# A masked attention layer and a graph layer: the low parts of the value rows of tiles 8 to 31 made by GpSimd

## The diff under test

The low parts of chunks 2 to 4 (tiles 8 to 31) are made by GpSimd in two passes: `xfull` times the scale into `work`, then `work` minus the high part into `xaug`. The vector engine keeps chunks 0 and 1. The passes stand between the casts that GpSimd issues. ScalarE makes the high part of the last chunk one pair earlier (9 in place of 10). The waits of the mask loads that overwrite `work` and `x`, and of TensorE on the low parts, name the new semaphores.

```diff
--- before.py
+++ after.py
@@ -45,6 +45,7 @@
     MP = 4
     FIRST = [(0, 1), (1, 1), (2, 2), (4, 2), (6, 2), (8, 2), (10, 2), (12, 2), (14, 2), (16, 2)]
 
+    XV = 2
     XPART = [(0, 4), (4, 8), (8, 16), (16, 24), (24, 32)]
     EPRE = 2.0 ** 5
     ECAST = 2.0 ** 10
@@ -155,6 +156,8 @@
         xs_step = sem("xs_step")
         x_hi = sem("x_hi")
         x_lo = sem("x_lo")
+        xs_done_p = sem("xs_done_p")
+        x_lo_p = sem("x_lo_p")
         u_done = sem("u_done")
         rn_scaled = sem("rn_scaled")
         u_done_a = sem("u_done_a")
@@ -239,7 +242,7 @@
         def u_bank(g):
             return 4 + g % 4
 
-        XAUG_AT = (0, 2, 4, 7, 10)
+        XAUG_AT = (0, 2, 4, 7, 9)
 
         LAG0 = LAG + 1
 
@@ -284,8 +287,10 @@
             def load_mask(b, cs=range(MP)):
                 if b == NB - 2:
                     sp.wait_ge(uT_filled, UG)
+                    sp.wait_ge(x_lo_p, len(XPART) - XV)
                 if b == NB - 1:
-                    sp.wait_ge(x_lo, len(XPART))
+                    sp.wait_ge(x_lo, XV)
+                    sp.wait_ge(x_lo_p, len(XPART) - XV)
                     sp.wait_ge(chain, 5 * (XB - 1) + 3)
                 for c in cs:
                     sp.wait_ge(piece_cast[c], 16 * b)
@@ -396,6 +401,19 @@
                     last = nc.gpsimd.tensor_scalar(work[:, t, :], xfull[:, t, :], rn[:, t:t + 1], USC, ALU.mult, ALU.mult)
                 last.then_inc(u_done_p, 1)
 
+            def xaug_scale_p(c):
+                ts = slice(*XPART[c])
+                pool.wait_ge(xs_step, 5)
+                pool.wait_ge(uT_filled, XPART[c][1] // 4)
+                nc.gpsimd.tensor_scalar(work[:, ts, :], xfull[:, ts, :], col(C_XS), 1.0, ALU.mult, ALU.mult).then_inc(xs_done_p, 1)
+
+            def xaug_lo_p(c):
+                ts = slice(*XPART[c])
+                pool.wait_ge(xs_done_p, c - XV + 1)
+                pool.wait_ge(x_hi, c + 1)
+                nc.gpsimd.tensor_tensor(xaug[:, ts, D + 1:XC], work[:, ts, :], xaug[:, ts, 0:D],
+                                        ALU.subtract).then_inc(x_lo_p, 1)
+
             pool.wait_ge(x_head, 16)
             cast_first(0)
             inverse_norms(0)
@@ -406,8 +424,18 @@
             inverse_norms(3)
             cast_first(3)
             unit_rows_p(NC - 1)
-            for f in range(4, len(FIRST)):
-                cast_first(f)
+            cast_first(4)
+            xaug_scale_p(2)
+            cast_first(5)
+            cast_first(6)
+            xaug_lo_p(2)
+            cast_first(7)
+            xaug_scale_p(3)
+            cast_first(8)
+            xaug_lo_p(3)
+            cast_first(9)
+            xaug_scale_p(4)
+            xaug_lo_p(4)
             for k in range(MP, 2 * MP + 2):
                 cast(k)
             def power(done, o, n):
@@ -799,7 +827,7 @@
                     mask_pair(0, m)
                     if tiny and m == 0:
                         uT_lo_part(2)
-                    if m in XAUG_AT:
+                    if m in XAUG_AT[:XV]:
                         xaug_lo(XAUG_AT.index(m))
                     if m == 1:
                         uT_lo_part(3)
@@ -1021,8 +1049,10 @@
 
             def weigh_first(m):
                 for c, (t, _) in enumerate(XPART):
-                    if t == 2 * m:
+                    if t == 2 * m and c < XV:
                         pe.wait_ge(x_lo, c + 1)
+                    elif t == 2 * m:
+                        pe.wait_ge(x_lo_p, c - XV + 1)
                 weigh(m, m)
 
             for m in range(NP):
```

## The computation

```python
norm2 = jnp.linalg.norm(x, axis=1, keepdims=True)
cos = beta[0] * (x @ x.T) / (norm2 @ norm2.T + 1e-07)
masked = cos + (1.0 - adj) * -1000000000.0
P = jax.nn.softmax(masked, axis=1)
x = _layernorm(x + P @ x, axis=-1)
x = _layernorm(x + jnp.matmul(adj, jnp.matmul(x, weight)), axis=-1)
```

## The kernel as it stood

| | before |
|---|---|
| time, median of 3 (lowest to highest) | 483.36 us (483.09 to 487.58) |
| span of the profiled execution, first to last instruction | 481.0 us |
| TensorE matmul busy | 468.9 us, 97% |
| VectorE busy | 382.1 us, 79% |
| ScalarE busy | 319.5 us, 66% |
| GpSimd busy | 60.3 us, 13% |
| chain that ended last | TensorE 90%, VectorE 4%, DMA 4% |

### Its profile

One profiled execution on the slowest core, in us unless ns is written; L12 is line 12 of the kernel. 1 busy time (PEld: TensorE's weight loads), 2 busy tenths in 40 slices (PEclk: granted clock), 3 DMA queues, 4 the chain that ended last, 5 costly groups with the idle time before them and its releaser, 6 DMA issues.

```text
span 481.0 us, 8977 instructions
## 1 busy us (share of the span) xinstructions
PE 468.9 (97%) x3551; PEld 308.1 (64%) x3551; DVE 382.1 (79%) x600; ACT 319.5 (66%) x375; POOL 60.3 (13%) x75
## 2 busy tenths in 40 slices
PE   7889999999999999999999999999999999999995
PEld 7556676766767676666767676676764444444484
DVE  4899999999999999999999999999974043221363
ACT  5989887989798898979888897988862000000000
POOL 5811010110110020020102002000100000000011
PEclk9999999999999999999999999999999999999998
DMA  8999999999999999979995997950052000111102
GB/s 199 93 119 116 120 108 110 108 127 180 92 129 152 113 120 147 112 99 94 159 159 45 152 105 116 94 123 22 0 175 75 15 23 24 43 44 45 44 24 65
DMA packets 101530, 46.78 MB, mean 97 GB/s; under 512 B 69376, under 2 KB 98944, under 8 KB 101504
## 3 DMA queue, kind: packets, MB, share of 16 engines
q0 software_dynamic: 20064, 16.78, 42.8%
q1 hardware_dynamic: 81152, 29.63, 30.9%
q10 hardware_dynamic: 288, 0.07, 0.1%
HBM read 73.99 MB, written 22.81 MB: 201 GB/s over the span
## 4 chain that ended last, share of the span: by engine, by line
PE 90%; DVE 4%; DMA 4%; issue 1%; POOL 0%; POOLq 0%; SPq 0%; DVEq 0%
PE psum L1002 23%; PE psum L1062 22%; PE psum L1006 12%; PE psum L981 11%; PE psum L980 11%; PE psum L979 11%; DVE E L715 1%; DMA adjT<-adj_bytes 1%; DMA adjT<-in_x 1%; DMA adj_bytes<-in_adj 1%; DVE el L723 1%; PE psum L1078 1%; DMA uT<-x_parts 1%; DVE uT L595 1%; DVE xaug L787 1%
## 5 line engine op out<-in xcount | busy, mean ns | idle before, releaser
L1002 PE MATMUL psum<-xaug,eh 128*128 128x257 f16 x1024 | 184.7, 274 | 2.1 <-DVE uT L595 1.6
L473 ACT ACTIVATE E<-psum,sc 128x1024 f32<-128x1024 f32 x128 | 154.4, 1206 | 36.5 <-PE psum L981 35.5
L1006 PE MATMUL psum<-xaug,el 128*128 128x129 f16 x1024 | 175.7, 221 | 0.0
L715 DVE SCALAR_TENSOR_TENSOR E<-E,adjT 128x1024 f32<-128x1024 f32 x128 | 156.1, 1219 | 10.0 <-ACT E L473 9.1
L723 DVE SCALAR_TENSOR_TENSOR el<-E,eh 128x1024 f16<-128x1024 f32 x128 | 155.7, 1217 | 0.0
L482 ACT ACTIVATE eh<-E 128x1024 f16<-128x1024 f32 x128 | 134.6, 1051 | 3.8 <-DVE E L715 3.4
L1002 PEld LDWEIGHTS psum<-xaug,eh 128*128 128x128 f16 x1024 | 99.4, 98 | 28.5 <-DVE el L723 2.2
L1062 PE MATMUL psum<-adjT,uT 128*128 128x512 fp8e4 (+1 forms) x576 | 112.3, 355 | 0.5 <-DMA uT<-x_parts 0.5
L1006 PEld LDWEIGHTS psum<-xaug,el 128*128 128x128 f16 x1024 | 100.3, 98 | 14.0
L979 PE MATMUL psum<-uT 128*128 (+1 forms) x256 | 97.1, 379 | 0.0
L980 PE MATMUL psum<-uT 128*128 (+1 forms) x256 | 97.0, 379 | 0.0
(11 more groups left out here) (83 smaller groups left out, 187.2 us busy)
## 6 DMA issues: line engine op xcount, KB each, us to landing
adj_bytes<-in_adj POOLq DMA_DIRECT2D x27, 512.0 KB, 11.4
adj_bytes<-in_adj POOLq DMA_DIRECT2D x9, 256.0 KB, 7.1
x_rows<-x SPq DMA_DIRECT2D x8, 256.0 KB, 3.3
E<-x_rows SPq DMA_DIRECT2D x8, 256.0 KB, 3.0
out<-E SPq DMA_DIRECT2D x16, 128.0 KB, 2.2
x_parts<-x1p SPq DMA_DIRECT2D x7, 256.0 KB, 4.1
adjT<-in_x SPq DMA_DIRECT2D x3, 512.0 KB, 6.8
uT<-x_parts SPq DMA_DIRECT2D x2, 512.0 KB, 5.6
```

Of the source, the lines that this page charges most:

```text
L473: nc.scalar.activation(E[:, m % RING, :, :], S[m % 2], ACT.Exp, bias=col(C_BB), scale=col(C_BS)).then_inc(e_done, 1)
L715: nc.vector.scalar_tensor_tensor(out=e, in0=e, scalar=EPRE, in1=mask_bytes(b, m), op0=ALU.mult, op1=ALU.min).then_inc(masked, 1)
L1002: return nc.tensor.matmul(O[t][:, 0:XC], eh[:, s, a, cols], xaug[:, j, :], start=start, stop=stop)
L1006: return nc.tensor.matmul(O[t][:, 0:D + 1], el[:, s, a, cols], xaug[:, j, 0:D + 1], start=False, stop=False)
```

## A guess before measuring

The prediction took TensorE to bound this stretch and subtracted only the stretched pair's 0.46 us: 483.36 - 0.46 = 482.9 us, with late casts covered by slack. The range was 481.8 to 484.3 us.

## Timing with the edit

Run time went up by 1.8%.

| | before | after |
|---|---|---|
| time, median (lowest to highest) | 483.36 us (482.75 to 487.58) | 492.40 us (491.77 to 493.78) |
| ratio, 95% interval | | 1.0182 (1.0144 to 1.022) |
| profiled execution: time, span | span 481.0 us | 493.78 us, span 492.0 us |
| GpSimd busy | 60.3 us | 81.8 us |
| VectorE busy | 382.1 us | 380.7 us |

Both have five executions. The kernel became slower by about 9 us, where a gain of half a microsecond was forecast. The timeline of GpSimd after shows the first oddity. Between the casts of the mask (L391) it holds the new passes (L408 the scaling, L414 the difference).

What follows compares the result with a forecast made beforehand.

Steps and rivals of the forecast that it cites:

- What bounds the stretch: TensorE bounds the stretch, needing 2.64 us from one pair of score tiles to the next where nothing holds it up.
- the gain of 0.46 us: Only the stretched pair from 32.82 to 35.92 us lies on the path to the end: 3.10 - 2.64 = 0.46 us.
- What a GpSimd pass takes: Each of six added GpSimd passes of 1024 elements a partition: at most 8 x 362 ns = 2.9 us.
- the value rows themselves are ready several pairs before TensorE weighs with them: GpSimd's low parts of the value rows were claimed ready several pairs before TensorE's use; no time was added for them.
- The 3.84 us taken off the vector engine: Three vector engine passes of 1.28 us are removed; the two behind the stretched pair give back next to nothing.
- The way to slower: GpSimd passes take 8 us, the block's last casts come some 10 us late, TensorE stands about 3.5 us: 486.9 us.
- perhaps 1 us: Lateness of a mask cast behind the GpSimd passes, against slack of 5.5 us at the mask of tile pair 12.

## Review

### Why the prediction was wrong

The main cause of the 9 us is that the GpSimd passes and the vector engine's instructions with two SBUF inputs shut each other out, in a stretch where the vector engine has no pause. It shows in two ways. In the changed kernel the first difference (tiles 8 to 15) takes 13.96 us where 2.06 us were measured for it alone; TensorE idles 7.46 us for its result, and the granted clock falls to about half, which costs 2.85 us more until it is back. And where a pass does get in at once, the vector instruction behind it takes 3.09 us in place of 1.21, so GpSimd's work is charged to the vector engine all the same. With the passes kept, their results unused and the vector engine making all low parts itself, the kernel was still slower than before by a ratio of 1.0161.

- **What bounds the stretch, and the gain of 0.46 us.** The prediction said that TensorE needs 2.64 us for a pair, that one pair took 3.10 us, and that the change would give back the difference. It did: that pair took 2.64 us after the change. The gain was the right size and lost in what followed.
- **What a GpSimd pass takes.** The prediction scaled 362 ns for 128 elements to at most 2.9 us. Alone the difference takes 2.06 us and the scaling 1.12 us, so the size was on the safe side. But this is the length of a pass that meets no vector instruction with two SBUF inputs.
- **The step that failed: "the value rows themselves are ready several pairs before TensorE weighs with them", with the passes at "at most" 2.9 us.** The first difference began at 30.99 us and TensorE wanted its rows at 37.54 us, 6.55 us or two and a half pairs later. A pass of 2.9 us fits into that; this one took 13.96 us. The step took GpSimd's idle time for time in which it can work, and left out that both engines read SBUF. A row that the sum rests on may have held a sign of it (no run tested that): 362 ns was the median of eight equal scalings, and the last and longest took 1845 ns, while the vector engine made a low part and a mask. After the change the same scaling took 0.36 us, and the low part beside it 1.60 in place of 0.85 us.
- **The 3.84 us taken off the vector engine.** The passes put more back than that. With the vector engine made to wait for the first difference behind the mask of pair 4, it lost 7.4 us by that wait and by four stretched instructions, TensorE stood up to 1.43 us at a time for the vector engine's low parts, and the kernel took 487.55 us, a ratio of 1.0064 to the kernel before run beside it.
- **The way to slower.** The prediction named slow passes, but of 8 us each and by way of late casts of the mask, at 486.9 us; that is 0.7% slower, and slower by over 1% had a chance of 5%. One pass was slow, not all, and it struck TensorE first by way of the value rows. The cast behind it went out 12.4 us late where the sum said perhaps 1 us. Late casts cost 1.0 us in the changed kernel, and nearly 5 us in the profile of a kernel with a short GpSimd instruction of 0.31 us ahead of the first difference (492.18 us).
- **The clock.** It was left out of the sum. 1.38 us and 1.47 us of the delay are matmuls at half clock behind the idle time of 7.46 us.

That the vector engine's row keeps the first pass out was shown by moving its end: with a wait of the vector engine put behind the mask of pair 6, the pass ended 1.92 us behind the new stop, after 8.29 us in place of 13.96, and the time was 488.31 us. With the wait behind the mask of pair 4 it took 3.75 us. In the profiles of both kernels TensorE is 4.7 us late behind block 1, against 10.96 us in the changed kernel; so about 6 us come from the one long pass, and 4.7 us are left when the vector engine pauses for it.

Open is why this pass loses at every border between two vector instructions (ten in the changed kernel), while others win at the first or second. In small kernels 40 passes at 15 moments, with TensorE and ScalarE idle or at work, took 2.08 to 3.14 us. The passes of tiles 16 to 31 took 2.07 to 3.09 us in every profile of the whole kernel. The first one took 3.75 us in the kernel that leaves its result unused, where the vector instruction that came next was a low part of value rows; there the place of the result and the vector engine's work changed too, so that run doesn't tell which of them let it in. Four things don't explain it by themselves: a slow first use (2.06 us in a small kernel, the first time too), memory traffic (0 GB/s between 40 and 45 us, while the pass still waited until about 43 us), TensorE waiting for the result (the passes of tiles 16 to 31 have such a reader too), and the moment within the running vector instruction (all 15 let it in).

### What to carry to other kernels

Before moving work from the vector engine to GpSimd, look whether both will read SBUF at the same time: if the vector engine runs end to end on instructions with two SBUF inputs, the moved pass can come back as longer vector instructions, as here, or wait for a pause that may not come. Idle time of GpSimd beside a vector engine saturated with such instructions isn't capacity. In these runs a pass was cheap beside vector instructions with an input in PSUM, beside ScalarE, and in a pause that the kernel had anyway. A longest instruction of five times the median for equal work is worth a look before the median is scaled up.

### What the runs showed of the hardware that was not expected

- A GpSimd pass can lose to vector instructions with two SBUF inputs for as long as they come end to end: 13.96, 10.38 and 8.29 us for a pass of 2.06 us, each ending 1.92 to 1.93 us behind the vector engine's first pause. A pause of 0.49 us was enough.
- In other places the same pass gets in between two such instructions without any pause (2.79 us, and the vector instruction behind it 3.09 us). Which of the two happens could not be told from the rows.
- With one input in PSUM the vector engine and GpSimd didn't meet: 12 vector instructions at 681 to 693 ns beside a pass of 2.07 us. These were also shorter and of another operation than the ones that did.
